# Scan: the second run started from the upper parts of the first run's last rows, in one ring of row tiles

### Which function is being tuned?

```python
def step(w, b):
    def f(carry, inp):
        nxt = inp + _conv1d(carry, w, b)
        return (nxt, nxt)
    return f
xs = jnp.moveaxis(x, 2, 0)
d0 = xs[0]
_, d_rest = jax.lax.scan(step(down_w, down_b), d0, xs[1:])
D = jnp.concatenate([d0[None], d_rest], 0)
seq = jnp.concatenate([D[Hh - 3::-1], D[Hh - 1:Hh]], 0)
u0 = D[Hh - 1]
_, u_rest = jax.lax.scan(step(down_w, down_b), u0, seq)
U = jnp.concatenate([u0[None], u_rest], 0)[::-1]
ws = jnp.moveaxis(jnp.moveaxis(U, 0, 2), 3, 0)
r0 = ws[0]
_, r_rest = jax.lax.scan(step(right_w, right_b), r0, ws[1:])
R = jnp.concatenate([r0[None], r_rest], 0)
l0 = R[Ww - 1]
_, l_rest = jax.lax.scan(step(left_w, left_b), l0, R[Ww - 2::-1])
L = jnp.concatenate([l0[None], l_rest], 0)[::-1]
return jnp.moveaxis(L, 0, 3)
...
x = x + _L3_conv_ref(_gn(x), ...)
```

### Which lines change?

Both runs become one sequence of 254 slots' rows in one ring of 134 row tiles (`ROWS` is 127; row n of run 1 is row 127 + n of the ring). The first eight rows of run 1 take their inputs from two sources. The places that come from earlier, finished rows of run 0 are taken from `cols_in`. The five pairs of places that come from the last ten rows of run 0 get only the upper bits of the lead part of those rows, copied and transposed by DVE (row 0) and ACT and DVE (rows 1 to 7, tile `first_in`). Parts 1 and 2 of these places are added by PE in the same PSUM tile in which parts 1 and 2 of the row are formed, with a selecting matrix `turn_part` that POOL builds between the two convolution layers. The bank of a sum alternates over both runs, and run 1's order of sums is fixed by whether the slot is odd.

```diff
 GROUP_SLOTS = 2
 BELOWS = 8
+ROWS = LAST + 1
+FRONTS = 134
+BY_PARTS, PART_PAIRS = 8, 5
 SUM = 4
 SELF, PAIRED, PRODUCTS = 4, 30, 3
 PASSES, TAPS, ATT_PASSES = 11, 9, 7
...
-        fronts = place("fronts", LAST + 2 * LAG + 1, PARTS, PADU)
+        fronts = place("fronts", FRONTS, PARTS, PADU)
...
+            s0 %= FRONTS
+            t = fronts[0:SPAN, s0, part:part + n, :] if step is None else fronts[0:SPAN, s0:s0 + step * (n - 1) + 1:step, part, :]
             return t.bitcast(BF16).rearrange("p n (u two) -> p n two u", two=2)[:, :, 1, :]
...
+        EARLY_TURNS = next(i for i, (first, k) in enumerate(batches(0)) if first + k > LAST - 2 * PART_PAIRS + 1)
...
+        def part_rows(parity, part, pairs=slice(0, PART_PAIRS)):
+
+            lowest = LAST - parity - 2 * (pairs.stop - 1) + LAG * part
+            return upper(lowest, part, pairs.stop - pairs.start, step=2)[:, ::-1]
...
+            if run_ == 1 and n < BY_PARTS:
+                return first_in[0:SPAN, n, :], None
...
+                    then_wait(pool.memset(turn_part[:, :, :, :], 0.0))
+                    for pw in range(2):
+                        src = slice(HALF * pw, HALF * pw + C)
+                        for parity in range(2):
+                            pool.tensor_copy(turn_part[src, pw, parity, HALF * parity:HALF * parity + C], eye[src, src]).then_inc(turn_built, 1)
+                            pool.wait_ge(turn_built, 2 * pw + parity + 1)
...
             pool.dma_start(fronts[C:HALF, 0, 0, 1:1 + U], d["ones_rows"][:, 0, :]).then_inc(ones_in, 16)
+            pool.dma_start(first_in[C:HALF, :, :], d["ones_rows"][:, 0:BY_PARTS, :]).then_inc(ones_in, 16)
...
-            def rest_late(run_, m, part):
-
-                n = m - LAG * part
+            def rest_late(m, part):
+
+                row = m - LAG * part
+                run_, n = divmod(row, ROWS)
                 if n in PARTED:
 
-                    pe.matmul(rest_out(m, part), one_part[0:SPAN, :], upper(source_of(run_, n) + LAG * part, part)[:, :, 1:1 + U],
+                    pe.matmul(rest_out(m, part), one_part[0:SPAN, :], upper(ROWS * run_ + source_of(run_, n) + LAG * part, part)[:, :, 1:1 + U],
                               start=False, stop=False, skip_group_check=True)
-                product(rest_out(m, part), 0, rest_way(run_, m, part), upper(m - 1, part), part == 1 and m == FIRST_REST, True).then_inc(lower_done[part], 1)
+                if run_ == 1 and n == 0:
+
+                    pe.matmul(rest_out(m, part), one_part[0:SPAN, :], upper(0, 1)[:, :, 1:1 + U], start=False, stop=False, skip_group_check=True)
+                if run_ == 1 and n < BY_PARTS:
+
+                    pw, u = n % 2, n // 2
+                    for parity in range(2):
+                        mm = pe.matmul(rest_out(m, part)[:, 0, 0:PART_PAIRS], turn_part[0:SPAN, pw, parity, :], part_rows(parity, part)[:, :, 1 + u],
+                                       start=False, stop=n == 0 and parity == 1, skip_group_check=True)
+                if run_ == 0 or n:
+                    mm = product(rest_out(m, part), 0, way_to(row), upper(m - 1, part), part == 1 and m == FIRST_REST, True)
+                mm.then_inc(lower_done[part], 1)
...
             pe.wait_ge(scan_w, 3)
+            pe.wait_ge(turn_built, 4)
+            sums = {}
             for run_ in range(2):
 
-                sums = {}
                 for s, i in batch_ready(run_).items():
+                    odd = s if s % GROUP_SLOTS else s + 1
                     for part in range(PARTS):
-                        sums.setdefault(s - 1 if part < PARTS - 1 else s if s >= LAST else s + 1, []).append((i, part))
-                for s in range(THIRDS):
-                    m = s + 1
-                    if s <= LAST:
-                        pe.wait_ge(lead_ready, (LAST + 1) * run_ + s + 1)
-                    if s < LAST:
-                        product(ps_lead[:, 0:U].rearrange("p (n u) -> p n u", u=U), 0, way_of(run_, s + 1), upper(s, 0), True, True).then_inc(lead_done, 1)
-                    for part in (1, 2):
-                        if LAG * part <= m <= (SECONDS, THIRDS)[part - 1]:
-                            wait(pe, lower_ready[part], rests_to(run_, s, part))
-                            rest_late(run_, m, part)
-                    for i, part in sums.pop(s, []):
-                        sum_part(run_, i, part)
-                    if s % GROUP_SLOTS:
-                        rest_ahead(run_, s + 2, 1, 1)
-                    else:
-                        rest_ahead(run_, s + 2, 2, 1)
-                        rest_ahead(run_, s + 2, 2, 2)
-                pe.wait_ge(lower_ready[2], rests_to(run_, THIRDS, 2))
-                for s in sorted(sums):
-                    for i, part in sums[s]:
-                        sum_part(run_, i, part)
+                        sums.setdefault(odd - 2 if part < PARTS - 1 else odd, []).append((run_, i, part))
+            for s in range(THIRDS):
+                m = s + 1
+                if s < ALL_ROWS_OF_SCAN:
+                    pe.wait_ge(lead_ready, s + 1)
+                if m < ALL_ROWS_OF_SCAN and follows(m):
+                    product(ps_lead[:, 0:U].rearrange("p (n u) -> p n u", u=U), 0, way_to(m), upper(s, 0), True, True).then_inc(lead_done, 1)
+                for part in (1, 2):
+                    if LAG * part <= m <= (SECONDS, THIRDS)[part - 1]:
+                        wait(pe, lower_ready[part], rests_to(s, part))
+                        rest_late(m, part)
+                for run_, i, part in sums.pop(s, []):
+                    sum_part(run_, i, part)
+                if s % GROUP_SLOTS:
+                    rest_ahead(s + 2, 1, 1)
+                else:
+                    rest_ahead(s + 2, 2, 1)
+                    rest_ahead(s + 2, 2, 2)
...
+                if i == EARLY_TURNS:
+                    act.wait_ge(turned, turns_to(i - 1))
+                    act.copy(first_in[0:SPAN, 1:BY_PARTS, PART_PAIRS:U], cols_in[0:SPAN, 1:BY_PARTS, PART_PAIRS:U]).then_inc(early_cols, 1)
+                    act.wait_ge(lead_ready, LAST)
+                    for parity, pairs in ((0, slice(1, PART_PAIRS)), (1, slice(0, PART_PAIRS))):
+                        src = part_rows(parity, 0, pairs)
+                        for pw in range(2):
+                            ws = slice(2 - pw, BY_PARTS, 2)
+                            us = slice(1 + ws.start // 2, 1 + BY_PARTS // 2)
+                            act.copy(first_in[HALF * parity:HALF * parity + C, ws, pairs], src[HALF * pw:HALF * pw + C, :, us].rearrange("p v u -> p u v")).then_inc(early_cols, 1)
...
                 if run_ == 1 and n == 1:
-                    dve.wait_ge(turned, turns_to(LAST_TURN))
-                if run_ == 1 and n == 2:
+                    dve.wait_ge(early_cols, 5)
                     dve.wait_ge(first_cols, 2)
+                if run_ == 1 and n == BY_PARTS:
+                    dve.wait_ge(turned, turns_to(SUMS[0] - 1))
                 if batch is not None and batch != input_of(run_, n - 1)[1]:
...
-            def first_column():
-
-                dve.wait_ge(turned, turns_to(LAST_TURN - 1))
-                dve.tensor_copy(fronts[0:SPAN, 0, 0, 2:1 + U], cols_in[0:SPAN, 0, 1:U])
-                dve.wait_ge(sum_done, SUMS[0])
-                first, k = batches(0)[LAST_TURN]
-                src = ps_sum[LAST_TURN % 2][:, 0:k * U].rearrange("p (n u) -> p n u", u=U)
-                rows = [src[:, LAST - parity - first, :] for parity in range(2)]
-                dve.tensor_copy(fronts[0:HALF, 0, 0, 1:2], rows[0][0:HALF, 0:1])
-                dve.tensor_copy(fronts[HALF:SPAN, 0, 0, 1:2], rows[1][0:C, 0:1]).then_inc(lead_ready, 1)
-                for parity in range(2):
-                    dve.tensor_copy(cols_in[HALF * parity:HALF * parity + C, 2:W:2, 0], rows[parity][0:C, 1:U]).then_inc(first_cols, 1)
-
...
+            def turn_early(parity, pairs):
+
+                dve.wait_ge(lead_ready, ROWS - parity - 2 * pairs.start)
+                here = slice(HALF * parity, HALF * parity + (C if parity else HALF))
+                dve.tensor_copy(fronts[here, ROWS, 0, 1 + pairs.start:1 + pairs.stop], part_rows(parity, 0, pairs)[0:here.stop - here.start, :, 1])
+
+            def turn_last():
+
+                dve.wait_ge(lead_ready, ROWS)
+                dve.tensor_copy(fronts[0:HALF, ROWS, 0, 1:2], upper(LAST, 0)[0:HALF, :, 1]).then_inc(lead_ready, 1)
+
+            def turn_later():
+
+                for pw in range(2):
+                    ws = slice(2 - pw, BY_PARTS, 2)
+                    dve.tensor_copy(first_in[0:C, ws, 0], upper(LAST, 0)[HALF * pw:HALF * pw + C, 0, 1 + ws.start // 2:1 + BY_PARTS // 2]).then_inc(first_cols, 1)
+
+            ready = {s + 2: i for s, i in batch_ready(1).items() if i >= LAST_ADDED}
...
+            for s in range(1, THIRDS + 1):
+                if s < ALL_ROWS_OF_SCAN and follows(s):
+                    lead(*divmod(s, ROWS))
```

(116 more changed lines are left out.)

26 lines of the change are left out of this document (11 added, 15 removed).

### Where does the old version spend its time?

The page is one execution under the profiler, slowest core; times in us unless marked ns, Lnnn a source line. Parts: engine busy times, 40 slices in busy tenths (PEclk is TensorE's granted clock), DMA queues, the critical chain, the costliest instruction groups (busy, mean ns, idle before and its releaser), DMA issues.

```text
span 404.3 us, 13352 instructions; the slowest of 8 cores (401.5 to 404.3 us)
## 1 busy us (share of the span) xinstructions
PE 358.8 (89%) x4990; PEld 326.5 (81%) x4990; DVE 282.1 (70%) x1281; ACT 187.4 (46%) x553; POOL 198.5 (49%) x415
## 2 busy tenths in 40 slices
PE   3589997579999997489999998599999989999996
PEld 3579993568898885378798995399999979999995
DVE  4856855698875659735576758777777767778775
ACT  3667536866665555535665554483134441111110
POOL 7211210155777676062655555355555545556674
PEclk9989999699999999689999999779999997999999
DMA  5876770152222000062222100000000000000101
GB/s 140 214 163 135 142 200 2 39 139 63 63 58 66 18 2 2 2 154 53 61 59 64 26 0 2 2 4 4 3 5 4 5 3 4 4 3 6 31 25 32
DMA packets 15475, 20.23 MB, mean 50 GB/s; under 512 B 8857, under 2 KB 9897, under 8 KB 15378
## 3 DMA queue, kind: packets, MB, share of 16 engines
q1 hardware_dynamic: 13376, 14.20, 14.9%
q0 software_dynamic: 1664, 4.82, 5.2%
q10 hardware_dynamic: 370, 0.35, 0.4%
HBM read 6.98 MB, written 0.79 MB: 19 GB/s over the span
## 4 chain that ended last, share of the span: by engine, by line
PE 54%; DVE 15%; POOL 11%; issue 9%; DMA 5%; ACT 4%; POOLq 0%; SPq 0%; DVEq 0%
PE bank L792 12%; PE bank L887 11%; POOL below L641 9%; PE bank L721 7%; PE bank L911 5%; PE bank L817 3%; PE bank L799 3%; PE bank L828 2%; DMA taps<-xh 2%; PE bank L826 2%; DMA x_rows<-in_x 2%; PE bank L930 2%; PE bank L846 2%; PE bank L681 2%; PE bank L838 1%
## 5 line engine op out<-in xcount | busy, mean ns | idle before, releaser
L887 PE MATMUL bank<-fronts,w_part 112*128 112x32 bf16 x2280 | 116.5, 182 | 4.3 <-DVE fronts L1551 1.7
L641 POOL TENSOR_TENSOR below<-fronts 112x64 f32<-112x64 f32 x258 | 75.3, 292 | 64.6 <-DVE fronts L1580 56.0
L887 PEld LDWEIGHTS bank<-fronts,w_part 112*128 112x128 bf16 x2280 | 90.7, 98 | 7.9 <-DVE fronts L1580 1.7
L911 PE MATMUL bank<-fronts,w_part 112*128 112x64 bf16 x1149 | 81.5, 199 | 0.0
L792 PE MATMUL bank<-w_conv,taps 128*128 128x288 f32 x504 | 77.3, 299 | 0.4 <-ACT v_ring L1096 0.2
L1580 DVE TENSOR_TENSOR fronts<-bank,below 112x32 f32<-112x32 f32 x508 | 75.5, 188 | 3.0 <-PE bank L887 2.1
L792 PEld LDWEIGHTS bank<-w_conv,taps 128*128 128x128 f32 x504 | 70.2, 188 | 2.0 <-ACT v_ring L1096 0.9
L911 PEld LDWEIGHTS bank<-fronts,w_part 112*128 112x128 bf16 x1149 | 58.9, 100 | 0.0
L555 POOL TENSOR_TENSOR qk_lo<-qk_now,qk_hi 128x384 fp32r<-128x384 f32 x30 | 31.5, 1052 | 41.2 <-ACT v_ring L1096 36.0
L1092 ACT CAST qk_hi<-bank 128x192 fp32r<-128x192 f32 x60 | 20.1, 335 | 34.6 <-PE bank L799 29.1
L930 PE MATMUL bank<-fronts,one_part 112*128 112x128 bf16 (+3 forms) x195 | 33.8, 228 | 0.4 <-DVE fronts L1580 0.2
(11 more groups left out here) (197 smaller groups left out, 670.7 us busy)
## 6 DMA issues: line engine op xcount, KB each, us to landing
taps<-xm SPq DMA_DIRECT2D x19, 160.0 KB, 2.5
taps<-xh SPq DMA_DIRECT2D x31, 80.0 KB, 2.4
taps<-xm SPq DMA_DIRECT2D x21, 63.0 KB, 2.7
taps_c<-taps SPq DMA_DIRECT2D x30, 40.0 KB, 2.0
taps_c<-taps SPq DMA_DIRECT2D x30, 36.0 KB, 2.0
raw<-in_raw_small SPq DMA_DIRECT2D x1, 720.0 KB, 7.5
raw<-in_taps SPq DMA_DIRECT2D x1, 720.0 KB, 9.1
raw<-in_raw_small POOLq DMA_DIRECT2D x1, 720.0 KB, 5.1
```

The lines of the kernel that those rows point to most:

```text
L641: pool.tensor_tensor(below[0:SPAN, s % BELOWS, at:, :], fronts[0:SPAN, s, at:2, 1:1 + U], upper(s, at, 2 - at)[:, :, 1:1 + U], ALU.subtrac ...
L887: mm = pe.matmul(out, w_part[part][0:SPAN, 3 * way + du, :], front[:, :, du:du + U], start=first and du == 0, stop=last and du == 2, skip_ ...
L911: pe.matmul(rest_out(m, part, len(piece)), w_part[order][0:SPAN, 3 * rest_way(run_, m, part) + du, :], front[:, :, du:du + U], start=order ...
```

### How long did it take before?

| | |
|---|---|
| time, median of 3 runs | 408.06 us (408.04 to 409.02) |
| time of the profiled execution | 406.23 us |
| its span, slowest core (core 5) | 404.3 us |
| spans of the 8 cores | 401.5 to 404.3 us |
| PE busy | 358.8 us (89%), 4990 matmuls |
| PEld busy | 326.5 us (81%) |
| DVE busy | 282.1 us (70%) |
| ACT busy | 187.4 us (46%) |
| POOL busy | 198.5 us (49%) |
| TensorE's mean granted clock, core 5 | 0.953 |

### What was expected?

The prediction took the loop of three lead matmuls on TensorE and one VectorE addition to set the scan's slot, 0.53 to 0.54 us. It summed 408.06 - 2.69 - 0.6 + 0.9 + 0.4 + 0.2 to 406.3 us, range 404.8 to 407.5.

### Faster or slower?

Faster: a run takes 0.53% less time than it did.

Over 7 executions of each kernel the changed one takes 404.86 us (median; 403.73 to 419.65), the one before 407.83 us (405.63 to 409.02). The ratio is 0.9947, 95% interval 0.9924 to 0.997: faster by 2.2 us, with 1.2 to 3.1 us possible. The highest time is that of an execution in which one half of the chip ran at a lower clock; the ratio leaves it out. The profiled execution took 404.21 us with a span of 402.3 us; the spans of the eight cores are 400.4 to 402.3 us (before: 401.5 to 404.3).

A forecast was written before the change was run, and what follows sets the result against it.

The forecast's parts named there:

- The joint: Where the scan's first run hands over to its second: 3.77 us shrinks to two slots, 1.08 us, saving 2.69 us.
- the vector engine's new copies: VectorE's added copies around the last rows of the first run: they delay it by about 0.4 us.
- The clock: TensorE's half clock after the handover, about 6 us long, costs some 0.6 us and goes once TensorE is fed.
- The small matmuls: First eight rows of the second run: net some 28 added matmuls cost 0.9 us where TensorE is full.
- The sum bank: TensorE may wait 0.2 us for a sum bank, as ScalarE copies five small pieces before transposing the last sums.
- The ways to a slower time: Late ScalarE copies, half clock staying, dearer small matmuls and GpSimd's queue: end at 409.5 us; slower given 0.08.
- The scalar engine's five copies: Slower case, at the handover: they come too late and their lag passes to the transpositions, 1.5 us.
- GpSimd's building of the selecting matrix: Slower case, between the two convolution layers: four dependent copies in GpSimd's queue cost 0.7 us.

### Why was the prediction right, and which steps of it missed?

The forecast was 406.3 us, in a range of 404.8 to 407.5, faster by 1.8 us; measured were 404.86 us and a ratio of 0.9947 (0.9924 to 0.997). Against the 408.06 us that the sum started from, that ratio is 405.9 us. The main cause of the gain is the one named: the second run of the scan starts sooner. From the last row of the first run to row 1 of the second it was 3.77 us on all eight cores, and it is 1.27 us now (median; 1.26 to 1.41). With this place alone made 1.2 us longer again, by four useless copies on the vector engine, the scan gave back 1.3 of the 1.7 us that it had gained, and the kernel took 0.9997 (0.9981 to 1.0013) of the time before. Point by point, where a slot is the time from one row of the scan to the next, 0.53 us where nothing disturbs it:

- **The joint, right.** Said: row 1 comes two slots after the last row, 1.08 us, so 2.69 us less, and 0.4 us are lost to the vector engine's new copies, net 2.29. Measured: 1.27 us, and the slots ahead of it longer by 0.24 us together, net 2.26 us. The copies stand in the loop that sets the slot, since each lead row needs the vector engine as well.
- **The clock, wrong.** Said: the half clock behind the joint costs 0.6 us and goes, because TensorE is now kept fed. Its price was right: with TensorE fed artificially in the old kernel, the first 19 slots of the second run took 10.02 us on the cores that kept full clock, against 10.54. But it did not go, and this is the step that failed: the premise "kept fed". After the change TensorE still waits for the vector engine around the joint, once for 0.38 us (43 matmuls in 2 us there, 58 in 2 undisturbed us ahead of it), and the clock still fell to half, 1.2 GHz, for 3.4 us on four cores and 6.8 us on four. With 26 useless matmuls put into those waits it stayed at 1.00 on all eight cores, and the 19 slots took 10.61 us in place of 11.11. So 0.50 us that the sum had counted as gained are still there to be had. The Trainium skill, page "TensorE: Matmul & The Clock Gate", section "A second HAM failure mode: psum-queue depth-cycling", tells of a kernel whose clock goes to and fro because the engine idles briefly between groups of matmuls; the trace agrees in that short waits were enough, the longest 0.38 us, though here the clock fell only once, behind the joint.
- **The small matmuls, mis-sized.** These are the 28 with the selecting matrix that add, in rows 1 to 7 of the second run, the lower parts of the places that come from the last ten rows of the first. Said: the full engine's pace, 0.9 us. Measured: 0.34 us at full clock (10.61 with them, 10.27 without, both with TensorE fed). In the changed kernel, with its half clock, leaving them out brought 0.53 us (11.11 against 10.58), but a part of that is that the half clock then lasted less. TensorE is nearly full, but the slot is set by the loop with the vector engine, and what room is left in a slot takes more than half of them for nothing. The two costs act on each other: taking away either one brings 0.50 or 0.53 us, both together 0.84. The same page of the Trainium skill, section "Wait — 56ns, not 53.3ns?", gives about 25 ns as the least time from one matmul's start to the next, however small; an estimate from that figure is 0.7 us for 28 in an engine that only issues, and the measured 0.34 us is below it, which fits slots that were not quite full.
- **The sum bank, right in size only.** Said: TensorE may wait 0.2 us for one of the two banks that sums are formed in, as the scalar engine first makes five new copies. Measured, with the small matmuls left out and TensorE fed: one slot of 0.75 us in place of 0.53, at the first sum of the second run, with TensorE waiting 0.17 us for the scalar engine. The new copies are not its cause, since the scalar engine had been idle for 1.17 us when it began to read the sum in question. The sums of both runs now follow each other without a pause, and as the last one of the first run holds only two rows, the bank is wanted again two slots after its sum is complete. In the changed kernel itself no core shows this wait, because the small matmuls keep TensorE busy in that slot.
- **The ways to a slower time.** The scalar engine's five copies came in time. GpSimd's building of the selecting matrix, given 0.7 us in the worst case, costs nothing: its 1.6 us lie in a wait of which 11.14 us remain, and with it built behind the convolution layers the stretch from the second to the third normalisation took 94.56 us instead of 94.59.

The 19 slots add up: 10.02 us for the old kernel at full clock, 0.34 for the small matmuls, 0.25 mostly at the sum bank and 0.50 for the half clock give 11.11. So it was in part luck that the total came out near: the 0.6 us of the clock did not come, and the small matmuls and the sum bank together cost 0.59 us and not 1.1. For rows 1 to 20 of the second run the forecast was +0.5 us in all (-0.6 + 0.9 + 0.2), the measurement +0.57.

The scan accounts for 1.7 us. The measured 2.2 us have an interval of 1.2 to 3.1 us, and a later comparison, of the kernel with the matrix built later, gives a gain of 0.5 to 4.5 thousandths, 0.2 to 1.8 us; both hold 1.7 us, and no place for more was found. Open stays why the stretch ahead of the last normalisation took about 0.35 us more in all profiles with the new scan but the one with the matrix moved, 92.73 to 92.80 us against 92.37 and 92.41. It is not counted in the scan's 1.7 us.

### What carries over to other kernels?

- In a chain of dependent small steps, a wait for results in full precision can be shortened by starting from the part that the next step multiplies anyway and letting the rest join through the accumulator that forms it already. Here 2.5 us of waiting went for some 0.8 us of added work around it.
- A gap on TensorE has a second price behind it. Count what the clock takes after it separately, and ask for each planned change whether the engine is then really fed: waits of 0.38 us and less kept the half clock, and 26 useless matmuls took it away.
- Added instructions on an engine that looks full are not to be priced at its full pace where the step is set by a loop across engines. Here 28 small matmuls cost 0.34 us and not 0.9.
- A term can have the right size and the wrong cause. Look at what the engine that is waited for was doing: here it had been idle for 1.17 us, so the copies that were blamed ahead of time were not what delayed it.

### What did the runs show of the hardware that was not expected?

- Short waits are enough for the clock. In the changed kernel TensorE was busy for 1.92 and 1.62 us of two stretches of 2.00 us at the joint (core 0), and the clock fell to 0.50; fed to 1.98 and 2.00 us it stayed at 1.00 on all eight cores. In the old kernel, fed in part (1.86, 1.99 and 1.76 us of 2.00 on core 0, no wait longer than 0.16 us), it fell on six cores of eight.
- With more waiting the half clock lasted longer. With TensorE idle for 0.46 to 0.48 us at the joint it was at half for 3.4 us on four cores and 6.8 on four; with a single wait of 1.56 us there, 6.8 us on six and 10.2 on two.
- Four copies of 112 x 512 values in 32 bits took VectorE 1.42 us, 0.36 us each; a copy of five values on 48 partitions took 0.16 us, and one of a single value on 64 partitions 0.15 us. So the small transposing copies are nearly all fixed cost.
